# One stage for the convolution and the feed-forward of a decoder layer

## The edit

Convolution and feed-forward become one stage of 160 slots, ten periods of 16. A period convolves four filters for all batches, in 16 units (one filter, two batches), and runs the 11 chunks of the feed-forward on 256 tokens that the period before has finished. The convolution is turned: products are the stationary operand and Toeplitz rows the moving one, all in fp16 halves, so its output has tokens and channels on the partitions and features along them. The gate then needs `ctx` rows repeated over 8 partitions (`ctx_gate`, loaded 1 MB per filter), and the sum over the channels is a product with a 0/1 matrix, `pick`. The skip term is a product with a block matrix per 16 rows of channels. `ctx` columns are loaded per filter (`ctxf`), and y1T is scaled instead of `ctx`; the maximum of `ctx` is taken in the step `FIRST`, chunk by chunk, with two small products instead of the reduction on POOL. The weight limits are computed in `LAST`, and 17 of the 33 ternary pieces are made there and in `DRAIN` (`below` on POOL, the rest on DVE); the other 16 in the first slots of the new stage. The fp32 Toeplitz copy, `toeplitz_near`, is gone, and with it four of twelve writes in `FIRST`. The new stage is unrolled, where the two before had loops.

```diff
+CTX_CHUNKS = 8
+CTX_MAX_SLOTS = (0, 1, 2, 4, 5, 6, 8, 9)
+CTX_SUM_SLOT, CTX_ROW_SLOT, CTX_PUT_SLOT, CTX_TAKE_SLOT, CTX_SCALE_SLOT = 10, 11, 12, 13, 14
+WSUM_SLOT, WALL_SLOT, LIMIT_SLOT = 0, 1, 2
+PIECES = 3 * HC
+PIECE_SLOTS = 4
+
+
+def early_pieces(now, slot):
+
+    if now == LAST:
+        return range(slot - LIMIT_SLOT - 1, slot - LIMIT_SLOT) if slot > LIMIT_SLOT else ()
+    return range(LAST_PIECES, EARLY_PIECES) if now == DRAIN and slot == DRAIN_PIECE_SLOT else ()
+
+
+LAST_PIECES = H - LIMIT_SLOT - 1
+EARLY_PIECES = LAST_PIECES + 4
+DRAIN_PIECE_SLOT = 5
...
-                    sp.wait_ge(qk_done, B * PAIRS)
-                    sp.wait_ge(v_done, B * SB)
-                    for c in range(KC):
-                        sp.dma_start(ctx_chunk(c), d["ctxT"][:, c * B:c * B + B, :]).then_inc(ctx_loaded[c], 16)
+                    sp.wait_ge(chunk_summed, B * 3)
+                    for p in range(PIECE_SLOTS):
+                        load_piece(p)
                 for blk in range(NBLK):
+                    if now == FIRST and blk < 2:
+                        for c in ((3, 4, 5), (6, 7))[blk]:
+                            load_ctx(c)
+                    if now == LAST:
+                        for p in range(PIECE_SLOTS + 4 * blk, PIECE_SLOTS + 4 * blk + 4):
+                            if p < EARLY_PIECES:
+                                load_piece(p)
...
+                    if now == DRAIN and blk == 0:
+                        sp.wait_ge(v_done, B * SB)
+                        sp.wait_ge(t["toep_written"], 16 * TOEP_PARTS)
+                        sp.dma_start(t["ctx_first"], d["ctxf"][0]).then_inc(t["ctx_first_loaded"], 16)
+                        for h in range(TOEP_SLOTS):
+                            sp.dma_start(t["toep"][:, h], d["toeplitz"][h].rearrange("a p n -> p a n")).then_inc(t["toep_loaded"][h], 16)
...
+                    if now == FIRST and slot == CTX_ROW_SLOT:
+                        pe.wait_ge(v_ready, n * SB + 1)
+                        pe.wait_ge(cmax_ready, 1)
+                        pe.matmul(ps_g[0:1, 0:P], ctx_max[:, CTX_CHUNKS:CTX_CHUNKS + 1], ident[:], start=True, stop=True, is_transpose=True,
+                                  skip_group_check=True).then_inc(ctx_row_done, 1)
+                    if now == FIRST and slot == CTX_TAKE_SLOT:
+                        pe.wait_ge(ones_ready, 1)
+                        pe.wait_ge(ctx_row_ready, 1)
+                        pe.matmul(ps_g[:, P:P + 1], ones[0:1, :], ctx_row[:], start=True, stop=True, skip_group_check=True).then_inc(ctx_all_done, 1)
...
+                    for p in early_pieces(now, slot):
+                        pool.wait_ge(limit_ready, 1)
+                        pool.wait_ge(piece_loaded[p % PIECE_SLOTS], 16 * (p // PIECE_SLOTS + 1))
+                        wait(pool, ternary_done, p - 1)
+                        pool.tensor_scalar(below[:, p % 2, :], piece(p), t["limit"][:, 1, p % 3:p % 3 + 1], None, ALU.is_lt).then_inc(below_done, 1)
...
-                dve.wait_ge(ctx_loaded[c], 16)
-                dve.tensor_reduce(t["ctx_max"][:, c:c + 1], ctx_chunk(c).rearrange("p b s -> p (b s)"), AX, ALU.max,
-                                  apply_absolute_value=True).then_inc(cmax_chain, 1)
+                dve.wait_ge(ctx_loaded[c % 3], 16 * (c // 3 + 1))
+                dve.tensor_reduce(ctx_max[:, c:c + 1], ctx_chunk(c), AX, ALU.max, apply_absolute_value=True).then_inc(cmax_done, 1)
...
+            def early_ternary(p):
+                c, k = p // 3, p % 3
+                if p == 0:
+                    dve.wait_ge(v_done, B * SB)
+                dve.wait_ge(below_done, p + 1)
+                dve.scalar_tensor_tensor(out=t["ternary"][:, c, k, :], in0=piece(p), scalar=t["limit"][:, 0, k:k + 1],
+                                         in1=below[:, p % 2, :], op0=ALU.is_gt, op1=ALU.subtract).then_inc(ternary_done, 1)
...
+                    if now == FIRST and slot in CTX_MAX_SLOTS:
+                        ctx_maximum(CTX_MAX_SLOTS.index(slot))
+                    if now == FIRST and slot == CTX_SUM_SLOT:
+                        dve.wait_ge(cmax_done, CTX_CHUNKS)
+                        dve.tensor_reduce(ctx_max[:, CTX_CHUNKS:CTX_CHUNKS + 1], ctx_max[:, 0:CTX_CHUNKS], AX, ALU.max).then_inc(cmax_ready, 1)
+                    if now == FIRST and slot == CTX_PUT_SLOT:
+                        dve.wait_ge(ctx_row_done, 1)
+                        dve.tensor_reduce(ctx_row[:], ps_g[0:1, 0:P], AX, ALU.max).then_inc(ctx_row_ready, 1)
+                    if now == FIRST and slot == CTX_SCALE_SLOT:
+                        ctx_scale()
+                    if now == LAST and slot == WSUM_SLOT:
+                        dve.wait_ge(chunk_summed, 3 * B)
+                        dve.tensor_reduce(wsum[:], t["w_sums"][:].rearrange("p b k -> p k b"), AX, ALU.add).then_inc(wsum_ready, 1)
+                    if now == LAST and slot == LIMIT_SLOT:
+                        weight_limits()
+                    for p in early_pieces(now, slot):
...
+                        early_ternary(p)
...
-            for c in (0, 1):
-                dve.tensor_scalar(ctx_chunk(c), ctx_chunk(c), scale, None, ALU.mult).then_inc(t["ctx_scaled"], 1)
...
+PAIRS_B = B // 2
+UNITS = FILTERS * PAIRS_B
+TOKENS = 2 * CH
+ROWS = FILTERS // 2
+TILE_UNITS = 4 * PAIRS_B
+TILES = FILTERS // 4
+GATED = 6
+LATE_PIECES = PIECES - EARLY_PIECES
+
+HID_AT, DOWN_LAG = 5, 2
+W_AT, U_AT, U_COPY_AT, Z_AT, Y1S_AT = (1, 9), (2, 10), (3, 11), (4, 12), (5, 13)
+RESID_AT, Y2_AT, Y2T_AT, Y2_HI_AT, Y2_LO_AT = (10, 2), (12, 4), (13, 5), (13, 5), (14, 5)
+SUM_AT, RESID3_AT, OUT_AT = 1, 2, 7
...
+        def slots(step):
+            for period in range(TILES + 2):
+                for u in range(TILE_UNITS):
+                    step(period, u, period * TILE_UNITS + u)
...
+            def load_rep(h):
+                wait(sp, gated_done, (h - 1) * PAIRS_B)
+                src = bass.AP(tensor=d["ctx_gate"].tensor, offset=h * 2 * CH * PAIRS_B * D,
+                              ap=[[PAIRS_B * D, 2 * CH], [0, CH], [1, PAIRS_B * D]])
+                sp.dma_start(rep[:, h % 2].rearrange("p b n -> p (b n)"), src).then_inc(rep_loaded[h % 2], 16)
...
+            def conv(n):
+                h, bp = n // PAIRS_B, n % PAIRS_B
+                if bp == 0:
+                    pe.wait_ge(toep_loaded[h % TOEP_SLOTS], 16 * (h // TOEP_SLOTS + 1))
+                if bp % 2 == 0:
+                    pe.wait_ge(lo_ready, 2 * h + bp // 2 + 1)
+                wait(pe, gated_done, n - 1)
+                for mb in range(KC):
+                    cols = slice(2 * (bp * KC + mb), 2 * (bp * KC + mb) + 2)
+                    for x, half in ((prod_hi, 0), (prod_hi, 1), (prod_lo, 0)):
+                        ins = pe.matmul(ps_c[:, n % 2, mb * P:D], x[:, h % 2, cols].rearrange("p g i j -> p (g i j)"),
+                                        toep[:, h % TOEP_SLOTS, half, 0:D - mb * P],
+                                        start=(mb == 0 and x is prod_hi and half == 0), stop=(mb == KC - 1 and x is prod_lo), skip_group_check=True)
+                ins.then_inc(conv_done, 1)
+
+            def sum_gated(h):
+
+                if h == 0:
+                    pe.wait_ge(const_chain, CONSTS)
+                pe.wait_ge(gated_done, (h + 1) * PAIRS_B)
+                if h % 2 == 0:
+                    wait(pe, resid_done, h // 2)
+                for bp in range(PAIRS_B):
+                    n = h * PAIRS_B + bp
+                    ins = pe.matmul(ps_r[bp * 32:bp * 32 + 32, :], pick[:, h % 2, :], gated[:, n % GATED, :],
+                                    start=(h % 2 == 0), stop=(h % 2 == 1), skip_group_check=True)
+                ins.then_inc(sums_done, 1)
...
+            def hidden(k, c):
+                n = k * HC + c
+                if c == 0:
+                    pe.wait_ge(y2_lo_ready, 2 * k + 2)
+                if k == 0:
+                    wait(pe, ternary_done, 3 * c + 2 - EARLY_PIECES)
+                wait(pe, g_ready, n - 1)
...
+            def down(k, c):
+                n = k * HC + c
+                pe.wait_ge(g_lo_ready, n + 1)
...
+            def step(period, u, n):
+                if n < UNITS:
+                    conv(n)
+                if u % PAIRS_B == SUM_AT and 0 <= n // PAIRS_B - 1 < FILTERS:
+                    sum_gated(n // PAIRS_B - 1)
+                if n < UNITS and u in U_AT:
+                    skip_product(2 * period + U_AT.index(u))
+                if (r := row_half(Y2T_AT, period, u)) is not None:
+                    y2_transposes(r)
+                if (at := chunk_at(period, u, DOWN_LAG)) is not None:
+                    down(*at)
+                if (at := hidden_at(period, u)) is not None:
+                    hidden(*at)
+
...
+            def product(h, half):
+                wait(dve, lo_ready, 2 * (h - 2) + half + 1)
+                if h == 0:
+                    dve.wait_ge(t["ctx_first_loaded"], 16)
```

(107 more changed lines are left out.)

802 lines of the change are left out of this document (311 added, 491 removed).

## The computation

```python
x = layernorm(x + attention(x))                     # 16 heads, softmax(a1) - lam * softmax(a2)
# convolution: v = y1; x1 = x2 = ctx; 256 rows = 32 filters x 8 channels, causal along 512 features
kv  = vr[:, :, :, None, :] * x2r[:, :, None, :, :]  # 8 x 8 products for each filter
y   = irfft(rfft(kv, n=2 * L) * k_f)[..., :L] + kv * skip
out = einsum('bhijl,bhil->bhjl', y, x1r)            # gate by channel i, sum over i
x = layernorm(x + out)
# feed-forward: w -> clip(round(w / mean|w|), -1, 1) * mean|w|
g = silu(x @ w1q.T) * (x @ w3q.T)
x = layernorm(x + g @ w2q.T)
```

## Where the time went without the edit

| | us |
|---|---|
| median of 3 executions (lowest, highest) | 1231.49 (1231.19, 1232.32) |
| profiled execution, own time | 1232.67 |
| its span | 1230.9 |
| PE busy in the span | 948.4 (77%) |
| DVE busy | 981.4 (80%) |
| ACT busy | 542.7 (44%) |
| POOL busy | 357.9 (29%) |

### Its profile

One profiled execution on the slowest core, in us unless ns is written; L12 is line 12 of the kernel. 1 busy time (PEld: TensorE's weight loads), 2 busy tenths in 40 slices (PEclk: granted clock), 3 DMA queues, 4 the chain that ended last, 5 costly groups with the idle time before them and its releaser, 6 DMA issues. The chain is left out here.

```text
span 1230.9 us, 21364 instructions
## 1 busy us (share of the span) xinstructions
PE 948.4 (77%) x6336; PEld 620.1 (50%) x6336; DVE 981.4 (80%) x1748; ACT 542.7 (44%) x1693; POOL 357.9 (29%) x485
## 2 busy tenths in 40 slices
PE   0486589897989798976468777777774599999996
PEld 0364466665666566644223332322231477777774
DVE  7655569896989698988569999999999586666664
ACT  0444577876887688777222222222221122222221
POOL 0000001010111011101148888888886011100011
PEclk9988799998999899986779999999998699999998
DMA  8137662433243324251022111121110501111100
GB/s 344 64 84 223 216 222 70 131 80 100 73 128 78 107 72 132 74 180 35 17 61 69 56 56 56 57 60 57 56 58 17 196 2 52 52 52 51 52 19 35
DMA packets 85117, 109.01 MB, mean 89 GB/s; under 512 B 9120, under 2 KB 70784, under 8 KB 83104
## 3 DMA queue, kind: packets, MB, share of 16 engines
q1 hardware_dynamic: 72640, 95.28, 25.6%
q10 hardware_dynamic: 12384, 12.58, 2.9%
HBM read 69.95 MB, written 21.10 MB: 74 GB/s over the span
## 5 line engine op out<-in xcount | busy, mean ns | idle before, releaser
L528 ACT ACTIVATE probs<-ps_s,neg_bias 128x256 f32<-128x256 f32 x512 | 236.0, 474 | 112.2 <-DVE neg_bias L636 74.4
L628 DVE TENSOR_REDUCE row_max<-ps_s 128x4 f32<-128x1024 f32 x128 | 156.2, 1220 | 72.2 <-PE ps_s L398 71.8
L802 PE MATMUL ps_conv<-prod_hi,toep 128*128 128x512 f16 x448 | 110.1, 387 | 86.9 <-DVE prod L893 48.1
L409 PE MATMUL ps_p<-x_hi,w_qkv 128*128 128x256 f16 x896 | 164.4, 282 | 14.4 <-DVE qk L648 10.0
L1095 PE MATMUL ps_h<-y_hi,ternary 128*128 128x256 f16 x704 | 159.7, 274 | 2.9 <-DVE y_lo L1252 2.9
L1095 PE MATMUL ps_h<-y_lo,ternary 128*128 128x256 f16 x704 | 159.6, 274 | 0.0
L596 POOL TENSOR_TENSOR o_lo<-o_whole,o_hi 128x256 f16<-128x256 f32 x32 | 21.9, 684 | 411.1 <-ACT o_hi L553 411.1
L833 ACT CAST prod_hi<-prod 128x1024 f16<-128x1024 f32 x32 | 33.4, 1045 | 242.1 <-DVE prod L893 230.0
L409 PE MATMUL ps_p<-x_lo,w_qkv 128*128 128x256 f16 x448 | 126.1, 281 | 0.0
L893 DVE TENSOR_TENSOR prod<-y1T,w_qkv 128x1024 f32 (+1 forms) x64 | 121.6, 1938 | 0.0
L802 PEld LDWEIGHTS ps_conv<-prod_hi,toep 128*128 128x128 f16 x448 | 39.9, 99 | 155.7 <-DVE prod L893 62.4
(11 more groups left out here) (151 smaller groups left out, 1981.7 us busy)
## 6 DMA issues: line engine op xcount, KB each, us to landing
stack<-qk SPq DMA_DIRECT2D x384, 64.0 KB, 2.0
w_chunk<-in_wffn SPq DMA_DIRECT2D x8, 1056.0 KB, 8.3
toeplitz<-filt_halves_dram ACTq DMA_DIRECT2D x8, 1024.0 KB
toep<-toeplitz SPq DMA_DIRECT2D x32, 256.0 KB, 2.7
w_part<-in_wffn SPq DMA_DIRECT2D x32, 176.0 KB, 2.4
x_stage<-in_xT SPq DMA_DIRECT2D x4, 1024.0 KB, 8.9
w_stage<-in_wproj SPq DMA_DIRECT2D x4, 1024.0 KB, 16.5
xT<-in_xT SPq DMA_DIRECT2D x8, 512.0 KB, 3.4
```

The source lines that it names most:

```text
L409: ins = pe.matmul(pair_sum(slot, now)[:, i, :], w4(w, w_at + i)[:, c, blk * P:blk * P + P], x[:, 1 - par, c * S:c * S + S], start=(c == 0 ...
L528: ins = act.activation(probs[:, slot % 4, w, s, :], ps_s[:, 2 * (slot % 2) + w, s, :], ACT.Exp, bias=neg_bias[:, slot % 2, w, s:s + 1], sc ...
L628: dve.tensor_reduce(row_max[:, hp], ps_s[:, 2 * hp:2 * hp + 2], AX, ALU.max).then_inc(max_done, 1)
L802: ins = pe.matmul(ps[:, par, lb, :], w, products[:, par, mb * B:mb * B + B].rearrange("p b i j -> p (b i j)"), start=all(x[0] != lb for x ...
```

## Forecast, written ahead of the run

PE was taken to bound the merged stage: period 0 at 52 us, seven periods 450, the end 70, together 572 against 612; with some 8 us more attention, 6 back and 10 for stalls, 1,203 us, 8 in 10 from 1,165 to 1,242.

## Measured

The changed kernel took 1257.03 us, median of 4 executions (1250.17 to 1261.1), against 1231.65 us before: a ratio of 1.02, 95% interval 1.0151 to 1.0249. It is slower by 2.0%; the forecast was 1,203 us. Its profiled execution took 1254.77 us, with a span of 1253.0 us. The kernel's granted clock was 0.92 to 0.93 in its executions, and where it was lower the time was longer (1250.2 us at 0.930, 1261.1 us at 0.923); its times spread more than those of before.

The account below looks back on a forecast made before the run.

Parts of the forecast that it names:

- the price of the 33 ternary weight pieces: Moved weight pieces, counted as DVE work at 0.75 us each: 13 in the last attention step, some 8 us; others in period 0.
- the merged stage at 572 us: Convolution and feed-forward run together, paying for the larger load: 572 us, against 612 from first convolution work before.
- the 10 us that had been set aside for new stalls: Allowance in the whole-kernel sum: some 10 us go to new stalls, at no named place.
- period 0: First period of the merged stage: no hidden chunks, but DVE's late ternary pieces and heavy loads; 52 us.
- last chunks, norm, store: End of the merged stage, behind the last convolution: unhidden norm, eleven chunks, norm and store; 70 us.
- PE sets the pace of the other periods: Merged stage after period 0: PE 64 us a period against DVE's 50, so seven periods take 450 us.
- Chunks behind the last convolution at about 4 us each: End of the merged stage: eleven chunks at about 4 us, as down waits for g_lo without a convolution to cover it.
- The channel sum in strips: Convolution: four fp32 products a filter go to overlapping 32-column strips of PE, about 1 us a filter.
- The first attention step is near zero: First attention step: loses four of twelve toeplitz writes, gains eight maxima of about 9 us; net near zero.
- The last step costs 8 us: Last attention step: gains 13 ternary pieces on DVE, some 8 us.
- The boundary gives 6 us back: Between attention and convolution: the scale leaves and PE's 12.4 us wait for toeplitz rows shortens; 6 us back.
- The way to slower that was named: Merged stage: DVE chains gate, product and chunk operations behind hidden; 2.5 us a filter, 80 us in all; slower overall 0.20.

## Review

### Why the prediction was wrong: the overlap was real, and 33 pieces of weights ate it

**The main cause.** The forecast was 1,203 us, the changed kernel took 1257.0 us, 25 us more than the kernel before. The step that failed is the price of the 33 ternary weight pieces, which the change moved to new places. The forecast counted them as DVE's busy time: some 8 us for 13 of them in the last attention step, 12 us for 16 in the first period of the merged stage, nothing for 4 in the closing step. The runs that left them out show 25.1 us for the 17 early ones (16.8 and 8.3 us in the two attention stretches) and 24.8 us for the 16 late ones: about 50 us against 20, most of it waits between engines. (The sum is an estimate; no run leaves out both. And a run that does not make the pieces measures what they cost where they stand, not what the kernel would take with them in a better place.)

Each set by itself makes the difference between slower and level with the kernel before. The early pieces stand in the last two steps of attention, where DVE's order of work holds up the exponentials. With them left out, and all else of the change in place, the kernel took 1224.8 us against 1231.2 us before (ratio 0.9935, 0.991 to 0.9961). The last attention step went from 53.3 us to 69.9 us with them, and was 53.1 us without. Timeline of the changed kernel in that step, one piece; start, duration, engine, operation, and in brackets the idle time before and what ended it:

```profile
592.03 0.43 ACT L609 CAST o_hi<-o_whole 128x256 f16<-128x256 f32 x1
...
592.54 0.67 POOL L652 TENSOR_TENSOR o_lo<-o_whole,o_hi 128x256 f16<-128x256 f32 x1 [7.22 <-ACT o_hi L609]
...
593.19 1.56 POOL L657 TENSOR_SCALAR early_below<-w_chunk,limit 128x512 f16<-128x512 f32 x1
...
594.79 0.85 DVE L700 SCALAR_TENSOR_TENSOR w_qkv<-w_chunk,limit,early_below 128x512 f16<-128x512 f32 x1 [3.29 <-POOL early_below L657]
...
595.57 1.21 DVE L717 TENSOR_REDUCE row_max<-ps_s 128x4 f32<-128x1024 f32 x1
...
597.01 0.47 ACT L584 ACTIVATE probs<-ps_s,neg_bias 128x256 f32<-128x256 f32 x1 [4.55 <-DVE neg_bias L725]
```

POOL, idle for 7.2 us, may not begin the comparison, because in its order the low half of the head's output comes first, and that hangs on ACT. DVE waits for the comparison in the same slot, the next head's row maximum waits behind DVE, and the exponentials wait 4.6 us for it. The Trainium skill says in "PSUM — Partial Sum Buffer", section "Engine vs sequencer instructions", that the queues of ScalarE, VectorE and GpSimdE are strict FIFO; these rows agree. DVE waited 13.6 us for comparisons in this step, in four pieces: three of them (3.1 to 3.8 us) behind the low half of a head's output, the fourth (3.4 us) behind the attention norm's row of tiny operations on POOL. With DVE merely one slot behind POOL, the same work made, the step took 58.2 us and the kernel 1241.5 us: 11.7 of the 16.6 us were the wait, the other 5 the work and 1.6 us of wait that were left.

In the closing step the last four pieces stand ahead of the first residual:

```profile
616.04 6.18 POOL L657 TENSOR_SCALAR early_below<-w_chunk,limit 128x512 f16<-128x512 f32 x4
...
617.64 1.17 DVE L700 SCALAR_TENSOR_TENSOR w_qkv<-w_chunk,limit,early_below 128x512 f16<-128x512 f32 x1 [2.76 <-POOL early_below L657]
...
622.93 0.74 DVE L764 SCALAR_TENSOR_TENSOR resid<-ps_g,attn_unscale,x_rows 128x512 f32<-128x512 f32 x1
...
623.73 0.61 PE L483 MATMUL ps_g<-w_out,o_hi 128*128 128x512 f16 x1 [6.20 <-DVE resid L764]
```

PE had finished the product that the residual needs at 617.5 us. It takes up the next one 6.2 us later, and the boundary, which lost the maximum and the scaling of `ctx` on the way, is no shorter for it (42.9 us against 41.1; 34.7 us without the early pieces).

**Where the gain of the overlap went.** The prediction put the merged stage at 572 us. From PE's first convolution product to the end it took 608.3 us, and the two stages before 607.1 us (from DVE's first product, 4.7 us ahead, where the forecast began to count: 612.9 and 611.9 us). So of the 50 us by which the span of 1253.0 us exceeds the forecast, 40.9 lie in this stage, 8.6 in the last attention step, 8.0 at the boundary and 2.5 in the steps ahead; the 10 us that had been set aside for new stalls come off. The terms of the stage:

| term | predicted, us | measured, us |
|---|---|---|
| first product to first gate | in the next | 11.9 |
| period 0 | 52 | 60.2 |
| seven periods | 450 | 466.4 |
| last chunks, norm, store | 70 | 69.8 |

- *Period 0, the mis-sized term*: 72.1 us with the start. It was summed as load; it is a chain. ACT and DVE pass a ternary piece on in each slot, in order, behind the product where the slot has one:

```profile
657.22 1.21 DVE L1186 TENSOR_TENSOR prod<-y1T,ctx_cols 128x1024 f32<-128x1024 f32 x1
...
658.47 1.05 ACT L1069 CAST prod_hi<-prod 128x1024 f16<-128x1024 f32 x1 [2.55 <-DVE prod L1186]
...
659.42 0.72 ACT L1075 ACTIVATE sign<-w_piece,limit 128x512 f16<-128x512 f32 x1
...
660.17 0.63 ACT L1078 ACTIVATE below<-sign 128x512 f16<-128x512 f16 x1
...
660.84 1.43 DVE L1201 SCALAR_TENSOR_TENSOR w_qkv<-w_piece,limit,below 128x512 f16<-128x512 f32 x1 [2.40 <-ACT below L1078]
...
662.20 0.68 DVE L1196 TENSOR_TENSOR gated<-ps_c,rep 128x512 f32<-128x512 f32 x1
...
662.93 0.60 PE L986 MATMUL ps_c<-w_qkv,prod_hi 128*128 128x512 f16 x2 [1.44 <-DVE gated L1196]
```

  From product to gate these are 5 us for a slot in which PE's twelve convolution matmuls take 3.1 us, mostly at the lower clock. The first gate of all, at 656.6 us, waited in the same order for the first piece to land. With the 16 late pieces and their transfers left out the 72.1 us became 47.3 us and the kernel took 1234.1 us (ratio to before 1.0017, 0.999 to 1.0044).

- *PE sets the pace of the other periods*: right for this kernel. A period took 66.4 us at full clock, 62.6 us of it PE's work; 64 were forecast for the work, and no wait. The 3.7 us of idle are four waits (1.5 for the skip input on POOL, 1.4 and 0.5 around the halves of y2, 0.3 for g). But the margin is thin: with a third of the convolution's matmuls left out, 8 us of PE work a period, a period still took 63.6 to 68.9 us (one execution). In the shortest, 2.5 us of the saving were lost to a clock of 0.97 and 3.0 us to new waits. Only with the norms shortened and the output products a slot later as well did it fall to 60.9 us and the kernel to 1190.1 us (one execution).

- *Chunks behind the last convolution at about 4 us each*: right in size and in cause; they took 4.05 us, 12.9 us of the eleven being waits for the low halves of g. The 70 us for the end came out at 69.8. With the output products three slots behind and not two, in the run that took 1190.1 us, a chunk took 2.6 us.

- *The channel sum in strips*: right; four fp32 products in about 1 us.

- *The first attention step is near zero*: not contradicted. The steps ahead of the last one took 2.5 us more, and the same code differed by up to 4.6 us there from profile to profile.

- *The last step costs 8 us*: failed; it cost 16.6. It was counted as 13 pieces of DVE's work. The work was within it, at 5 us or less; the wait for POOL, 11.7 us, was not in the sum, though the code has the comparison behind the head's output in POOL's order.

- *The boundary gives 6 us back*: right without the pieces (34.7 us against 41.1), and taken back by 8.3 us, the price of the early pieces there, above all of the four ahead of the residual, which were not in the sum.

- *The way to slower that was named*, DVE's products between the chunk operations holding up PE, did not come: with 44 of 66 us DVE has room, and PE waited for it by little, 2.2 us a period. Slower came through the pieces in attention. (Its price does not add up either: 80 us on top of 1,203 are 1,283 us, not 1,275.)

### What to carry to other kernels

Work moved into the gaps of an engine costs its place in that engine's order, not only its length: before placing it, read what stands ahead of it on each engine that it passes, and put a slot between the halves of a hand-over: that one slot gave 11.7 us in the last attention step, and a third slot between hidden and output products some 12 us at the end. A stage with two limits a few microseconds apart does not give back in full what one of them is cut by: of 8.2 us less work for PE, the waits for other engines took about 3. When two stages with opposite limits are merged, size the first and last periods as chains, since there the overlap has nothing to hide behind.

### What the hardware showed beside that

PE's granted clock fell in a run in which PE had less to do. In the changed kernel the periods with PE busy 62.6 of 66.4 us ran at 1.00. With the third convolution product left out (one execution), the periods ran at 0.95 to 0.97, PE's busy time being 56.9 to 58.8 us in them where the same matmuls took 54.4 us at full clock. In the period from 977.8 us the clock was 1.00 up to 984.7 us, with PE busy 4.2 of these 6.9 us and idle for 2.7 us in one piece; then it was 0.50, which is 1.2 of 2.4 GHz, and later in the period 1.00 again. The Trainium skill, "TensorE: Matmul & The Clock Gate", section "A second HAM failure mode: psum-queue depth-cycling", has a kernel whose TensorE idles briefly and often between groups of matmuls and whose clock swings by it; this run agrees. But a wait does not decide it alone: with the norms shortened and the output products a slot later as well, the same wait of 2.7 us stood in a period that ran at 1.00 and in others that ran at 0.97, and periods of one and the same code ran at 1.00 in some cases and at 0.97 to 0.98 in others (66.4 against 68.4 us). What decides between them stays open.

A comparison of 512 columns, fp32 to fp16, took POOL 1.56 us, where DVE needs 0.48 us for the same operation in the kernel before.
